# Silu of a shared expert as tanh on ScalarE and two GpSimd operations, inside the attention chunks

### What does this kernel compute?

```python
# second layer, attention
scores = jnp.einsum('bhqd,bhkd->bhqk', q, k) / jnp.sqrt(hd)
attn = jax.nn.softmax(jnp.where(causal, scores, mask_value), axis=-1)
...
# second layer, shared expert (SHARED_INTER = 1024)
z = jax.nn.silu(xf @ sw1.T) * (xf @ sw3.T) @ sw2.T
return (y + z).reshape(Bb, Ss, D)
```

### What does the change do?

For the pieces inside the attention chunks Silu(x) = x/2 (1 + tanh(x/2)) is now computed in parts. ScalarE writes tanh(x/2) into the piece and x/2 into one of four side tiles, and only then signals `t_sl`. GpSimd adds 1, waits for its pipe (`drain`), multiplies by the side tile, and signals a new semaphore `t_gz`, on which VectorE's product now waits. The last chunk's shared expert keeps Silu.

```diff
+        gateT1 = [part(22016 + CN * n, CN) for n in range(4)]
...
+            def shared_gates(i):
+
+                for f in range(SF):
+                    pool.wait_ge(t_sl, i * SF + f + 1)
+                    pool.tensor_scalar(actT1[:, f, :], actT1[:, f, :], 1.0, None, ALU.add)
+                    pool.drain()
+                    pool.tensor_tensor(actT1[:, f, :], actT1[:, f, :], gateT1[f % 4], ALU.mult).then_inc(t_gz, 1)
+
             for m, nb, parts in ((0, NB0, ((1, 0, 8), (2, 8, 4), (3, 12, 4))), (1, NB1, ((1, 0, 12), (2, 12, 4)))):
+                if m:
+                    for i in range(NCH - 1):
+                        shared_gates(i)
...
+            def shared_gate(i, f, banks):
+
+                act.wait_ge(t_g, i * SF + f + 1)
+                act.activation(actT1[:, f, :], ps[:, banks[f][0], :], ACT.Tanh, scale=0.5)
+                act.activation(gateT1[f % 4], ps[:, banks[f][0], :], ACT.Copy, scale=0.5).then_inc(t_sl, 1)
+
             def attention_chunk(i, first):
                 if not first:
-                    shared_silu(i - 1, 0, mixed_banks)
-                    shared_silu(i - 1, 1, mixed_banks)
+                    shared_gate(i - 1, 0, mixed_banks)
+                    shared_gate(i - 1, 1, mixed_banks)
...
             def shared_mul(i, f, banks):
                 ve.wait_ge(t_u, i * SF + f + 1)
-                ve.wait_ge(t_sl, i * SF + f + 1)
+                if banks is last_banks:
+                    ve.wait_ge(t_sl, i * SF + f + 1)
+                else:
+                    ve.wait_ge(t_gz, i * SF + f + 1)
                 ve.tensor_tensor(actT1[:, f, :], actT1[:, f, :], ps[:, banks[f][1], :], ALU.mult).then_inc(t_act, 1)
```

More of the change, by code:

```diff
@@ L228, in tower @@
         s_yo = [[sem(f"s_yo_{m}{k}") for k in range(2)] for m in range(2)]
-        s_g = [sem(f"s_g{m}") for m in range(2)]
         t_xn, t_xnT, t_xT, t_qk, t_qkT, t_v, t_vr = [sem(n) for n in ("t_xn", "t_xnT", "t_xT", "t_qk", "t_qkT", "t_v", "t_vr")]
@@ L233, in tower @@
         t_rs, t_rsr, t_g, t_u, t_sl, t_act, t_dn, t_ch = [sem(n) for n in ("t_rs", "t_rsr", "t_g", "t_u", "t_sl", "t_act", "t_dn", "t_ch")]
+        t_gz = sem("t_gz")
         s_chunk, CHUNK_AT = s_dtw + [s_idx], (256, 256, 256, 32)
@@ L923, in attention_chunk @@
                 if not first:
-                    shared_silu(i - 1, 2, mixed_banks)
+                    shared_gate(i - 1, 2, mixed_banks)
                 for t in range(CT):
@@ L929, in attention_chunk @@
                     if not first:
-                        shared_silu(i - 1, 3 + t, mixed_banks)
+                        shared_gate(i - 1, 3 + t, mixed_banks)
                     if t >= 2:
@@ L937, in attention_chunk @@
                 if not first:
-                    shared_silu(i - 1, 7, mixed_banks)
+                    shared_gate(i - 1, 7, mixed_banks)
             attention_chunk(0, True)
```

### What does the profiler show before the change?

How to read it: one execution, slowest core, us unless ns; L and a number is a source line. 1 busy time by engine, 2 the same in 40 slices (tenths; PEclk the granted TensorE clock), 3 DMA queues, 4 the chain that set the end, 5 groups by cost and what they waited for, 6 DMA issues and landing times.

```text
span 1648.8 us, 23044 instructions
## 1 busy us (share of the span) xinstructions
PE 1341.1 (81%) x7272; PEld 947.5 (57%) x7272; DVE 777.2 (47%) x1498; ACT 527.4 (32%) x895; POOL 536.1 (33%) x564
## 2 busy tenths in 40 slices
PE   0548799999898871999995878989999869998993
PEld 0223243353454461999993655756657468988993
DVE  1486589688687752111114536345463512222323
ACT  0354467777644300232331304215151101110110
POOL 5368789667674631111110000000000611111110
PEclk9968899899899985999997768898888989999997
DMA  5154174444443118899982000000000279998894
GB/s 133 19 146 117 48 182 127 126 105 108 134 128 77 42 43 217 248 271 268 277 266 87 1 1 0 1 0 0 0 1 1 94 187 238 239 236 231 238 236 140
DMA packets 72770, 206.67 MB, mean 125 GB/s; under 512 B 10464, under 2 KB 34784, under 8 KB 67904
## 3 DMA queue, kind: packets, MB, share of 16 engines
q1 hardware_dynamic: 51200, 178.95, 40.3%
q0 software_dynamic: 8832, 18.17, 4.0%
q10 hardware_dynamic: 12672, 8.75, 2.2%
HBM read 183.52 MB, written 22.31 MB: 125 GB/s over the span
## 4 chain that ended last, share of the span: by engine, by line
PE 41%; issue 32%; POOL 8%; DMA 5%; DVE 5%; POOLq 4%; ACT 2%; DVEq 1%; ACTq 1%; SPq 1%
PE ps L974 31%; DMA arena<-sorted 3%; PE ps L1105 3%; POOL ew_in L540 2%; POOL sorted L498 2%; PE ps L1119 2%; PE ps L1242 2%; DVE arena L1659 2%; PE ps L1135 2%; POOL ew_out L540 1%; POOL x_all L405 1%; POOL h_rows L403 1%; DVE ps L1654 1%; POOLq L506 0%; DMA arena<-token 0%
## 5 line engine op out<-in xcount | busy, mean ns | idle before, releaser
L1659 DVE TENSOR_TENSOR_SCAN arena<-arena,ps 128x1024 f32<-128x1024 f32 x96 | 219.5, 2287 | 36.6 <-ACT arena L797 14.8
L640 POOL DMA_INDIRECT token<-arena,ids_i x88 | 84.8, 963 | 449.0 <-DVE arena L1789 245.8
L974 PE MATMUL ps<-arena 96*128 96x128 f32 (+1 forms) x1680 | 222.3, 289 | 8.1 <-issue 8.1
L974 PEld LDWEIGHTS ps<-arena 96*128 96x128 f32 (+1 forms) x1680 | 213.7, 191 | 12.0 <-issue 12.0
L974 PE MATMUL ps<-xTF,wreg 96*128 96x512 f32 x352 | 194.7, 698 | 5.8 <-ACT arena L913 2.7
L974 PE MATMUL ps<-arena,ew_in 96*128 96x128 f32 x1248 | 152.3, 281 | 7.7 <-issue 7.7
L1105 PE MATMUL ps<-arena,pick 32*128 32x512 f32 x384 | 116.0, 692 | 50.1 <-DVE arena L1659 38.3
L974 PEld LDWEIGHTS ps<-arena,ew_in 96*128 96x128 f32 x1248 | 148.0, 196 | 11.4 <-issue 11.3
L494 POOL TENSOR_SCALAR x_all<-row_f 128x4 f32<-128x4 f32 (+2 forms) x5 | 1.2, 243 | 433.1 <-DVEq L1588 433.0
L974 PE MATMUL ps<-xT,wreg 96*128 96x512 f32 (+3 forms) x296 | 130.8, 589 | 7.5 <-DVEq L1844 5.4
L540 POOL TENSOR_TENSOR ew_in<-arena 128x1024 f32<-128x1024 f32 x48 | 112.6, 2352 | 65.4 <-PE ps L1119 38.1
(11 more groups left out here) (238 smaller groups left out, 1888.3 us busy)
## 6 DMA issues: line engine op xcount, KB each, us to landing
arena<-dt SPq DMA_DIRECT2D x64, 512.0 KB, 4.6
ew_in<-in_e_in SPq DMA_DIRECT2D x24, 768.0 KB, 9.2
arena<-in_e_in SPq DMA_DIRECT2D x24, 768.0 KB, 9.4
ew_in<-dt SPq DMA_DIRECT2D x32, 512.0 KB, 4.7
ew_out<-in_e_out SPq DMA_DIRECT2D x20, 675.0 KB, 6.7
arena<-in_e_out SPq DMA_DIRECT2D x20, 675.0 KB, 8.0
ew_in<-in_e_in SPq DMA_DIRECT2D x20, 576.0 KB, 6.9
arena<-in_e_in SPq DMA_DIRECT2D x20, 576.0 KB, 7.1
```

Of the source, the lines that this page charges most:

```text
L640: pool.indirect_dma_start(token_rows[m], bass.IndirectOffsetOnAxis(ids_i[k][:, 0:1], 0), yb[k], None)\
L974: last = pe.matmul(o, lhs, rhs, start=(n == 0), stop=(n == len(pairs) - 1))
L1659: ve.tensor_tensor_scan(hid[k % 3], dec[k % 3], bx.rearrange("p x t -> p (x t)"), 0.0, ALU.mult, ALU.add)\
```

### What were the times without the change?

| what | value |
|---|---|
| three timed executions | 1655.46, 1658.24, 1666.37 us (median 1658.24) |
| the profiled execution, first to last instruction | 1648.8 us |
| mean granted TensorE clock of the profiled execution | 0.887 of full speed |
| TensorE matmuls busy, whole span | 1341.1 us (81%) |
| ScalarE / GpSimd / VectorE busy, whole span | 527.4 / 536.1 / 777.2 us |
| ScalarE table loads at the Silu line | 16, 20.5 us |
| ScalarE table loads at the softmax's Exp line | 12, 15.4 us |
| busy from 1120 to 1160 us: TensorE, VectorE, ScalarE, GpSimd | 36.68, 16.87, 19.48, 0.00 us |

### Did it help?

Run time went up by 1.4%.

| | before | with the change |
|---|---|---|
| median time | 1656.85 us (1644.14 to 1666.37) | 1680.26 us (1674.71 to 1685.23) |
| ratio to before | 1 | 1.0136, 95% interval 1.0087 to 1.0186 |
| profiled execution, first to last instruction | 1648.8 us | 1683.4 us |
| from the first gate of the first mixed chunk to the first gate behind the last one | 309.0 us | 323.1 us |

The account below looks back on a forecast made before the run. The prediction took TensorE to set the pace in the three mixed chunks; three times (1.9 + 1.9 + 0.6) = 13 us lost, at most 5 gained, gave about 8 us slower, 1666 us, 8 in 10 between 1653 and 1680.

Parts of the forecast that it names:

- the likeliest class, within 1%: Whole kernel: a time within 1% of the kernel before, chance 0.70.
- The start of the chunk: At gate 1, VectorE's product and the copy of the transposed rows behind it were to move 1.9 us later.
- the chain: From the gate's start to VectorE's product: some 3.6 us, where Silu needed 0.6.
- the addition of 1: GpSimd's addition in the gate's chain, estimated at 0.9 us.
- a lower clock: New gaps may also lower the granted clock, 0.83 to 0.96 in the kernel before; no time was given for it.
- Piece 2: At gate 2, VectorE's product and the first masking behind it were to move 1.9 us later.
- the longer hold of the bank: At one of gates 3 to 7 the Copy was to hold the shared bank 0.6 us longer.
- the missing loads: Removed table loads in the mixed chunks: at most 5 us gained in all three, from TensorE's waits for ScalarE.
- the ceiling of 4.9: Limit of the direct gain: TensorE's waits of 2.7 us for Silu and 2.2 for the softmax's exponential, 1015 to 1250 us.
- Piece 7: Among gates 3 to 7, whose up-projections of 2 us or more and other VectorE work were to hide the chain.
- The sum: Three chunks times (1.9 + 1.9 + 0.6) = 13 us lost, at most 5 gained, so about 8 us slower.

### Why was the prediction right in direction and too small?

The forecast was 1666 us, about 8 us slower; the median was 1680.26, a ratio of 1.0136 to the kernel before (0.87% to 1.86% slower), 0.26 us above the upper end of the range of 1653 to 1680. The ratio lies in slower by over 1%, which had a chance of 0.24, and not in the likeliest class, within 1%.

**The main cause.** Tanh, Copy and GpSimd's two operations make a chain of 4.17 us from the gate's start to VectorE's product, where it was 1.72 with Silu. VectorE works in program order, and behind the products of pieces 1 and 2 stand the copy of the transposed rows and the first masking, on which TensorE waits. In the three chunks TensorE's waits for them rose from 4.0 to 10.6 and from 5.8 to 12.3 us. With the old Silu put back at pieces 0, 1, 2 and 7 alone, the three chunks took 305.2 us, against 309.0 before and 323.1 with the change, and the time was 0.9966 of before (0.9924 to 1.0009). With GpSimd's two operations replaced by one of VectorE (0.69 us), and all else of the change kept, they took 306.8 us and the time was 0.9939 of before (0.9896 to 0.9981). So it is GpSimd's part of the chain that costs, at the pieces where VectorE's next work is urgent.

Point by point, per chunk:

- *The start of the chunk was to lose 1.9 us.* It lost 4.2: the two segments from gate 1 to the last query and key eviction took 9.28 + 9.39 us instead of 5.92 + 8.58. This is the mis-sized term. Of it 2.2 us are the wait, 3.52 instead of 1.34: the chain was sized at 3.6 us and took 4.17, because the addition of 1 took 1.49 us, not 0.9. The other 2.0 us are the query and key matmuls behind the wait, which ran slower: 687 instead of 596 ns in the mean of all three chunks. The forecast named a lower clock and gave it no price. In the second chunk the granted clock stayed at 1.00 through these matmuls before, behind a wait of 1.34 us. With the change, behind a wait of 3.52 us, they began at 1111.17, and the clock fell to half about 0.9 us later and came back at about 1115.5:

```profile
1111.00:1112.00 1.00, 0.83 (x2) 0.49 (x3) 0.77 (x2) 0.00 (x0) 0.00 (x0) 1.00 0.00 0
...
1113.00:1114.00 1.00, 1.00 (x3) 0.46 (x2) 0.79 (x3) 0.00 (x0) 0.00 (x0) 0.50 0.00 0
...
1116.00:1117.00 1.00, 1.00 (x4) 0.52 (x3) 0.85 (x7) 0.39 (x1) 0.00 (x0) 1.00 0.00 0
```

(The rows are windows of the changed kernel: busy time of TensorE, its weight loads, VectorE, ScalarE and GpSimd, then the granted clock.) The two levels are 1.2 and 2.4 GHz, so 0.50 is the lower one. It is the same in every chunk: in the three kernels with a wait of 1.34 us (before, with the change in the loop alone, and with VectorE in GpSimd's place) the clock stayed at 1.00 through these matmuls, and in the three with a wait of 3.45 to 3.53 us it was at the lower level for part of them. The Trainium skill, page "TensorE: Matmul & The Clock Gate", section "Part 1: The HAM clock gate", has the same two levels and says that the clock falls after an idle time and comes back under load; these rows agree.

- *Piece 2 was to lose 1.9 us ahead of the masking.* It lost 10.30 - 8.15 = 2.15 us. Right but for the addition's size.
- *The softmax loop was to lose 0.6 us by the longer hold of the bank and to gain 1.6 us at most from the missing loads.* Its mean fell from 48.1 to 45.6 us, but it had scattered from 46.2 to 50.0 before, and it took 46.6 to 46.8 with the old Silu and its loads inside the loop and the change at the other pieces. Against that kernel, and both repeat to half a microsecond, the gain is 1.1 us, close to the forecast's 1.0 at most. TensorE's waits for ScalarE fell from 6.1 to 1.8 us in the three chunks, by 4.3, which stays under the ceiling of 4.9 (that was read from 1015 to 1250 us and not from the whole stretch). What such a ceiling leaves out is the clock. With the loads put back into the changed kernel the three chunks took 351.7 us instead of 323.1: the waits for ScalarE rose by 8.4 us, and the same matmuls took 304.7 us instead of 284.1, at a granted clock of 0.79 instead of 0.84. Beside the short chain the loads were worth less: with VectorE in GpSimd's place and the loads gone the three chunks took 2.2 us less than before, the operations added on VectorE included.
- *Piece 7 was counted as hidden.* It cost 24.76 - 23.90 = 0.9 us up to the next chunk; in the timeline of the second chunk TensorE waited 0.54 us for its product ahead of the down-projection. In all pieces together TensorE waited 2.4 us for products in the three chunks, and before not at all.
The sum was +2.8 per chunk, and the chunks show +4.7, or 14.1 us in all. Over the three chunks the waits ahead of the query and key matmuls and of the scores grew by 13.1 us (11.4 was forecast), those for products by 2.4, and those for ScalarE fell by 4.3; with 3.4 us of slower matmuls (6.0 more in the query and key matmuls, 2.6 less in the others) this makes 14.6, against 14.1 measured. So the direction came from the mechanism that was forecast, and the size was missed by the addition and by the clock. The medians differ by 23.4 us, and the interval of the ratio, times 1656.85, reaches from 14.4 to 30.8. The work outside the three chunks, the same in all kernels, took 1332.8 to 1360.3 us over six traces; the longest value was the changed kernel's own, while two other kernels that kept GpSimd's chain at the chunk's start had 1332.8 and 1345.6. Two thirds of the 20.5 us by which the changed kernel's value lies above that of before stand ahead of the first mixed chunk, which began at 993.8 us instead of 979.7, and no instruction of the change runs there. The 9 us between 14.1 and 23.4 are therefore not shown to be the change's.

### What carries over to other kernels?

Price a change of engines by the time from the input to the consumer at each place, and look at what stands behind that consumer in its engine's program order: the same chain cost no time inside the loop, where its loads were gone too, and 4.2 us at the chunk's start. A longer wait of TensorE can cost more than itself: of these 4.2 us 2.0 were slower matmuls at the lower clock behind the wait. A table load's price isn't the wait that carries ScalarE's name alone either: put back beside the long chain, the loads lengthened these waits by 8.4 us and the matmuls by 20.6. And when a detour through GpSimd is two operations, see first whether the engine that takes the result can do both in one: here one VectorE operation of 0.69 us replaced 2.75 us.

### What did the runs show of the hardware that was not expected?

GpSimd's one-input addition of 128 x 512 took 1.49 us at the shortest and 1.50 at the longest, longer than its two-input product of the same size, 1.26. The Trainium skill, page "GPSIMD Engine Reference", section "Engine selection", has one-input operations at roughly line rate; this operation, in place, was slower than the two-input one, and the measurement decides.

A GpSimd operation that begins while VectorE subtracts with two SBUF operands takes longer. With the change, in the second mixed chunk:

```profile
1141.93 1.76 DVE L1890 TENSOR_TENSOR arena<-arena 128x1536 f32<-128x1536 f32 x1
1142.62 2.19 POOL L660 TENSOR_TENSOR arena<-arena 128x512 f32<-128x512 f32 x1
```

The product overlaps the subtraction by 1141.93 + 1.76 - 1142.62 = 1.07 us and takes 2.19 instead of 1.26. In the kernel with the loads put back it was the first operation that met the subtraction, for 1.50 us, and took 2.84 instead of 1.49. Where a subtraction began while a GpSimd operation was already running, that operation kept its 1.49 us. The same page of the Trainium skill, section "Specifications", has GpSimd's SBUF interfaces shared with VectorE, with contention where VectorE reads two SBUF inputs; the trace agrees for a GpSimd operation that starts second. VectorE's subtraction in the rows above began while GpSimd's addition ran, up to 1142.48, and still took its usual 1.76 us.
